# Normalised linear attention on one core: the operands between two images turned by a DMA in float16 halves, and a product in three float16 passes

## The chip, the core and the metric

The kernel runs on one core of a Trainium2 chip. A core has five engines that run side by side, each with its own instruction stream: TensorE (PE, matmuls and turns into the accumulator memory PSUM; PEld is its weight load), VectorE (DVE), ScalarE (ACT), GpSimd (POOL) and SyncE (SP, which here only issues DMAs). They meet only at semaphores. The metric is the device time of one execution in microseconds (us), the median of several runs.

## What is computed

For each of 16 images with 256 channels and 64 x 64 = 4096 positions, the reference normalises over groups of eight channels, then does

```
qkv = einsum('oc,bcn->bon', w_qkv, x_normalised)
q, k, v = relu(q), relu(k), v                  # rows 0, 1, 2 of each triple
kv  = einsum('bnc,bnv->bcv', k, [v, 1])        # sum over all positions of an image
out = einsum('bnc,bcv->bnv', q, kv)
out = out[:-1] / (out[-1] + 1e-5)
y   = batchnorm(einsum('oc,bcn->bon', w_proj, out));  return x + y
```

All is float32. The kernel keeps that accuracy by writing a float32 operand as a float16 high half plus a float16 low half and multiplying in three passes (high x high, high x low, low x high).

## The kernel before

An image is cut in eight groups of 512 positions, 128 groups in all. The program is written as a row of *slots*, one for each group; a slot has two halves (i = 0 and i = 1), one for each 256 positions. Each engine's stream is a loop over slots s and halves i, so the order on each engine is the order of these loops; only semaphores tie them.

In half slot (s, i) PE does, for the group s: `keys` (12 matmuls), and `sums` of the half before (12 matmuls, which add the outer product of the keys and x over all positions of the image into two PSUM banks); for the group s - QLAG: `queries` (12); for the group s - OLAG: `outputs` (6 matmuls twice as wide). QLAG is 9 slots and OLAG 11. The lag is there because the queries of an image need weights that depend on the sums over that whole image: the query weights are scaled by the sums of the keys, and the value and output projections are folded, with the summed outer product, into one matrix per image, `mt`.

Around the slots where one image ends (s a multiple of eight), the stages between the images are written into the same streams. "Turned" means transposed, 128 x 128 at a time:

- DVE `sums_out` (L524): the sums of the keys, their reciprocals `rks`, one half of the scaled outer product `kx` and the scaled query weights `wqs`. ACT `sums_out` (L326) does the other half of `kx`. The next image's first `sums` waits until both have read PSUM.
- PE `turn_sums` (defined behind L674), in half (s, 1): four turns of `kx` into PSUM bank 6 and four of `wqs` into bank 4, as float32. Bank 6 belongs to `outputs` and bank 4 to `queries`, so both turns wait until DVE has read out the half slot just before: `finish` (L521, adds the output to x) for bank 6, `q_lo` (L511, the low half of the scaled queries) for bank 4.
- ACT `queries_weights` (L333) and DVE `turned` (L539, L541) copy the turned operands out of PSUM, the query weights as halves `wq`.
- PE `product` (L696), in half (s + 1, 0): four float32 matmuls `kxt` x `pvt` into bank 7; ACT (L337) and DVE (L545) split the result in the halves `mt`. `outputs` of half i = 1 writes bank 7, so PE waits there for DVE's `mt` (L672).

Beside that, in every half slot ACT does the high half of the queries, the relu of the keys (L302), the float16 cast of x (L296, i = 0) or the bias (L306, i = 1) and the relu of the queries (L312). DVE does the denominators (L502, L505), `finish`, the low half of the keys (L497), `q_lo`, and for i = 0 the statistics of a group ten slots ahead (`channel_stats`, L446). In three half slots of each image (from s = 5, i = 1) DVE also does one of three `group_stats` stages; POOL's `normalise` (L263) of the next image waits for the last. POOL's L268 makes the low half of x. SP issues, in each slot and in this order: the load of a group (L205), the store of one (L212), the DMA turn of the queries (`turn_q`, L228) and of x (`turn_x`, L220). All DMAs are on one queue. Each of the two turns is of one float16 tile of 128 x 2048, sixteen blocks of 128 x 128.

Of the kernel before, what the change touches and what calls it, by code (L numbers as in the profile page):

```python
# [11 lines left out]
P = 128  # L12
# [7 lines left out]
def attention_program(nc, x, w_qkv, w_proj, gamma, beta, bn_mean, bn_var, out):  # L20
# [10 lines left out]
    LIFT = 2.0 ** 15  # L31

# [4 lines left out]
    QLAG = NCH + 1  # L37
    OLAG = NCH + 3
    LEAD = OLAG
# [10 lines left out]
    with ctx:  # L50
# [24 lines left out]
        kx = sb("kx", [P, H, H, P])  # L75
        kxt = sb("kxt", [P, H, C])
        mt = sb("mt", [P, 2, H, 2, C], F16)
        wnq = sb("wnq", [P, H, C])
        wqs = sb("wqs", [P, H, C])
        wq = sb("wq", [P, 2, 2, H, C], F16)  # L80
        wkh = sb("wkh", [P, H, C], F16)
        wkl = sb("wkl", [P, H, C], F16)
        pvt = sb("pvt", [P, H, C])
# [87 lines left out]
        s_kx0 = sem("s_kx0")  # L171
        s_kx1 = sem("s_kx1")
        s_wqs = sem("s_wqs")
        s_kxT = sem("s_kxT")
        s_kxt = sem("s_kxt")
        s_wqT = sem("s_wqT")
        s_wqh = sem("s_wqh")
        s_wql = sem("s_wql")
# [19 lines left out]
        def _(sp):  # L198
# [32 lines left out]

            sp.dma_start(w3[:, :, :], wqkv_d).then_inc(s_w3, 16)
# [3 lines left out]
            for s in range(NC + OLAG + 1):  # L236
                if s + LEAD < NC:
                    load(s + LEAD)
                if 0 <= s - OLAG - 1 < NC:
                    store(s - OLAG - 1)  # L240
                if 0 <= s - QLAG - 1 < NC:
                    turn_q(s - QLAG - 1)
                if s + 1 < NC:
                    turn_x(s + 1)
            sp.wait_ge(s_store, 16 * NC)
# [30 lines left out]
        def _(act):  # L276
# [49 lines left out]
            def sums_out(b):  # L326
                act.wait_ge(s_sum, 2 * NCH * (b + 1))
                act.wait_ge(s_rks, b + 1)
                A.activation(kx[:, 0], ps_sum(0)[:, :, 0:P], ACT.Copy, scale=rks[:, 0:1]).then_inc(s_kx0, 1)

            def queries_weights(b):
                act.wait_ge(s_wqT, b + 1)
                A.copy(wq[:, b % 2, 0], ps_two(4)).then_inc(s_wqh, 1)  # L333

            def product_hi(b):
                act.wait_ge(s_m, b + 1)
                A.copy(mt[:, b % 2, :, 0, :], ps_two(7)).then_inc(s_mhi, 1)  # L337
# [3 lines left out]
            for s in range(NC + OLAG):  # L341
                for i in range(2):
# [6 lines left out]
                    if s and s % NCH == 0 and s <= NC:  # L349
                        if i == 0:  # L350
                            sums_out(s // NCH - 1)
                        else:
                            queries_weights(s // NCH - 1)
                    if s > 1 and s % NCH == 1 and s <= NC + 1 and i == 1:
                        product_hi(s // NCH - 1)
                    if i == 0 and s + 1 < NC:
                        split_hi(s + 1)
                    if s == 0 and i == 0:
                        act.wait_ge(s_wt, 3)
                        A.copy(pvt[:, :, :], ps_two(7)).then_inc(s_wthi, 1)  # L360
# [4 lines left out]
                    if i == 1 and s % NCH == NCH - 2 and s + 2 < NC:  # L365
                        group_std(s // NCH + 1)
                    if 0 <= uq < 2 * NC:
# [3 lines left out]
        def _(dve):  # L371
# [55 lines left out]
            def vectors():  # L427
# [11 lines left out]
                step(V.tensor_scalar(rho[:, :], rr[:, :], rallinv[:, 0:1], KAPPA, ALU.mult, ALU.mult))  # L439
# [84 lines left out]
            def sums_out(b):  # L524
                dve.wait_ge(s_sum, 2 * NCH * (b + 1))
                V.tensor_scalar_max(ksum[:, :], ps[:, 0:H, P], TINY).then_inc(s_ksum, 1)
# [3 lines left out]
                dve.wait_ge(s_rks, b + 1)  # L530
                V.tensor_scalar(kx[:, 1], ps_sum(1)[:, :, 0:P], rks[:, 1:2], None, ALU.mult).then_inc(s_kx1, 1)
                dve.wait_ge(s_ksum, 2 * b + 2)
                for h in range(H):
                    V.tensor_scalar(wqs[:, h, :], wnq[:, h, :], ksr[:, h:h + 1], None,
                                    ALU.mult).then_inc(s_wqs, 1)

            def turned(b):
                dve.wait_ge(s_kxT, b + 1)
                V.tensor_copy(kxt[:, :, :], ps_two(6)).then_inc(s_kxt, 1)  # L539
                dve.wait_ge(s_wqh, b + 1)  # L540
                V.tensor_tensor(wq[:, b % 2, 1], ps_two(4), wq[:, b % 2, 0], ALU.subtract).then_inc(s_wql, 1)  # L541

            def product_lo(b):
                dve.wait_ge(s_mhi, b + 1)
                V.tensor_tensor(mt[:, b % 2, :, 1, :], ps_two(7), mt[:, b % 2, :, 0, :], ALU.subtract  # L545
                                ).then_inc(s_mlo, 1)
# [15 lines left out]
            for s in range(NC + OLAG + 1):  # L562
                for i in range(2):
# [11 lines left out]
                    if s == 0 and i == 0:  # L575
                        vectors()
                        channel_stats(NCH)
                    if s == 0 and i == 1:
                        channel_stats(NCH + 1)
                    if s and s % NCH == 0 and s <= NC:  # L580
                        if i == 0:
                            sums_out(s // NCH - 1)
                        else:
                            turned(s // NCH - 1)
                    if s > 1 and s % NCH == 1 and s <= NC + 1 and i == 1:
                        product_lo(s // NCH - 1)
                    if i == 0 and s + LEAD - 1 < NC:
# [7 lines left out]
        def _(pe):  # L595
# [27 lines left out]
            def sums(u):  # L623
# [19 lines left out]
            def queries(u):  # L643
                g, i = divmod(u, 2)
                b, j = divmod(g, NCH)
                if j == 0 and i == 0:
                    pe.wait_ge(s_wql, b + 1)
                if u >= 2:
                    pe.wait_ge(s_qlo, u - 1)
                x_hi, x_lo = xsp[:, g % SR, 0], xsp[:, g % SR, 1]  # L650
                for n in range(2):
                    at = slice((2 * i + n) * P, (2 * i + n + 1) * P)
                    q_out = ps_q(u)[:, n, :]
                    for h in range(H):
                        T.matmul(q_out, x_hi[:, h, at], wq[:, b % 2, 0, h, :], start=(h == 0), stop=False)  # L655
                        T.matmul(q_out, x_hi[:, h, at], wq[:, b % 2, 1, h, :], start=False, stop=False)  # L656
                        last = T.matmul(q_out, x_lo[:, h, at], wq[:, b % 2, 0, h, :], start=False, stop=(h == H - 1))  # L657
# [105 lines left out]
```

## Time and profile before

| what | us |
|---|---|
| median of 3 runs (1494.09 to 1495.91) | 1495.65 |
| the profiled execution's own time | 1496.29 |
| its span, first to last instruction | 1494.5 |
| PE busy | 1414.8 |
| DVE, ACT, POOL busy | 949.3, 885.9, 468.4 |
| mean granted TensorE clock | 0.987 |

A matmul row's duration holds the pipeline's latency too; what a matmul costs in a stream is the distance from one start to the next. In the timelines, a bracket gives the idle time before an instruction and what ended it.

### The profile page before, as it was taken

Reading aid. Unit: us, or ns where it says so; the run is one execution under the profiler, and the core shown is the slowest. Engines: PE = TensorE matmul, PEld = TensorE weight load, DVE = VectorE, ACT = ScalarE, POOL = GpSimd, SP = SyncE. Lnnn points to the kernel's source line nnn. Section 1 sums busy time; section 2 is a strip of 40 time slices with the busy share of each in tenths; the row PEclk is TensorE's granted clock in tenths of the full one; section 3 lists DMA queues with packets and bytes.
Section 4 is the critical chain, followed back from the end, with each engine's and each line's share of the span. In section 5 each row is a group of like instructions: output and inputs, shape, how many; then the busy total and the mean of one; then the engine's idle time right before and its main releaser. Section 6 shows DMA issues by size and latency. Waiting matters only on the chain.

```text
span 1494.5 us, 29390 instructions
## 1 busy us (share of the span) xinstructions
PE 1414.8 (95%) x11028; PEld 1091.5 (73%) x11028; DVE 949.3 (64%) x2257; ACT 885.9 (59%) x2246; POOL 468.4 (31%) x391
## 2 busy tenths in 40 slices
PE   3899999999999999999999999999999999999987
PEld 2777777777777777777777777777777777777754
DVE  5557667576675656667576666666657666664465
ACT  2466565665656656666665656656565665656663
POOL 2543333233333223333232323323323333323200
PEclk8999999999999999999999999999999999999999
DMA  6779788787978968888787878978788787866667
GB/s 211 157 155 211 184 188 194 171 200 173 204 184 187 208 158 192 185 201 189 173 207 166 199 183 190 204 169 201 175 192 196 176 206 170 184 127 142 141 147 164
DMA packets 603886, 271.42 MB, mean 182 GB/s; under 512 B 537696, under 2 KB 537952, under 8 KB 603744
## 3 DMA queue, kind: packets, MB, share of 16 engines
q1 hardware_dynamic: 602384, 269.27, 79.4%
q8 instruction: 88, 1.44, 0.4%
q10 hardware_dynamic: 1360, 0.27, 0.1%
q14 instruction: 54, 0.44, 0.1%
HBM read 68.16 MB, written 67.11 MB: 91 GB/s over the span
## 4 chain that ended last, share of the span: by engine, by line
PE 82%; DVE 9%; ACT 5%; DMA 2%; issue 1%; POOL 1%; SPq 0%; ACTq 0%; DVEq 0%
PE ps L672 7%; PE ps L618 7%; PE ps L620 7%; PE ps L619 7%; PE ps L673 7%; PE ps L674 7%; PE ps L657 7%; PE ps L656 7%; PE ps L655 7%; PE ps L638 6%; PE ps L640 6%; PE ps L639 6%; DVE late L511 2%; DVE klo L497 2%; PE ps L696 2%; ACT khi L302 2%
## 5 line engine op out<-in xcount | busy, mean ns | idle before, releaser
L268 POOL TENSOR_TENSOR xsp<-xn,xsp 128x1024 f16<-128x1024 f32 x128 | 272.5, 2129 | 810.4 <-ACT xsp L296 810.4
L497 DVE SCALAR_TENSOR_TENSOR klo<-ps,khi 128x512 f16<-128x512 f32 x256 | 177.1, 692 | 284.6 <-ACT khi L302 284.5
L312 ACT ACTIVATE ps<-ps 128x256 f32<-128x256 f32 x512 | 191.0, 373 | 218.6 <-PE ps L657 218.6
L321 ACT ACTIVATE late<-ps,rden 128x256 f16<-128x256 f32 x512 | 215.0, 471 | 175.8 <-DVE rden L505 175.1
L618 PE MATMUL ps<-wkh,xsp 128*128 128x256 f16 x1024 | 280.2, 274 | 12.4 <-POOL xsp L268 12.3
L638 PE MATMUL ps<-xt,khi 128*128 128x258 f16 x1024 | 279.9, 273 | 6.2 <-DVE klo L497 4.8
L657 PE MATMUL ps<-wq,xsp 128*128 128x256 f16 x1024 | 281.8, 275 | 0.0
L656 PE MATMUL ps<-wq,xsp 128*128 128x256 f16 x1024 | 281.4, 275 | 0.0
L655 PE MATMUL ps<-wq,xsp 128*128 128x256 f16 x1024 | 281.0, 274 | 0.0
L640 PE MATMUL ps<-xt,klo 128*128 128x258 f16 x1024 | 280.9, 274 | 0.0
L620 PE MATMUL ps<-wkh,xsp 128*128 128x256 f16 x1024 | 280.2, 274 | 0.0
L619 PE MATMUL ps<-wkl,xsp 128*128 128x256 f16 x1024 | 280.2, 274 | 0.0
L639 PE MATMUL ps<-xt,khi 128*128 128x256 f16 x1024 | 278.8, 272 | 0.0
L263 POOL TENSOR_SCALAR xn<-xs,gneg,grstd 128x512 f32<-128x512 f32 x256 | 194.8, 772 | 111.8 <-DVEq L491 92.0
L511 DVE SCALAR_TENSOR_TENSOR late<-ps,rden,late 128x256 f16<-128x256 f32 x512 | 222.1, 476 | 2.8 <-ACT late L321 2.4
L302 ACT ACTIVATE khi<-ps 128x512 f16<-128x512 f32 x256 | 152.9, 597 | 108.6 <-PE ps L620 108.6
L672 PE MATMUL ps<-late,mt 128*128 128x512 f16 x512 | 196.8, 384 | 9.8 <-DMA late<-late 5.2
L521 DVE SCALAR_TENSOR_TENSOR xs<-ps,oscale,xs 128x512 f32<-128x512 f32 x256 | 192.0, 750 | 18.7 <-PE ps L674 18.3
L502 DVE TENSOR_SCALAR lifted<-den,deps 128x2 f32<-128x2 f32 x256 | 77.2, 301 | 197.0 <-ACT ps L312 193.9
L673 PE MATMUL ps<-late,mt 128*128 128x512 f16 x512 | 196.3, 383 | 0.0
L674 PE MATMUL ps<-late,mt 128*128 128x512 f16 x512 | 196.1, 383 | 0.0
L306 ACT ACTIVATE xs<-xs,obias 128x512 f32<-128x512 f32 x256 | 170.3, 717 | 0.0
(96 smaller groups left out, 1753.0 us busy)
## 6 DMA issues: line engine op xcount, KB each, us to landing
xs<-in_x SPq DMA_DIRECT2D x128, 512.0 KB, 4.4
out<-xs SPq DMA_DIRECT2D x128, 512.0 KB, 2.9
xt<-xsp SPq DMA_TRANSPOSE x128, 4.8
late<-late SPq DMA_TRANSPOSE x128, 4.5
late<-in_L_conv_w_qkv SPq DMA_DIRECT2D x1, 768.0 KB, 5.4
late<-in_L_conv_w_proj ACTq DMA_DIRECT2D x1, 256.0 KB, 5.6
bn<-in_L_conv_bn_gamma ACTq DMA_DIRECT2D x1, 1.0 KB, 7.8
bn<-in_L_conv_bn_beta ACTq DMA_DIRECT2D x1, 1.0 KB, 9.0
```

The lines of the kernel that those rows point to most:

```text
L618: T.matmul(k_out, x_hi[:, h, at], wkh[:, h, :], start=(h == 0), stop=False)
L619: T.matmul(k_out, x_hi[:, h, at], wkl[:, h, :], start=False, stop=False)
L620: last = T.matmul(k_out, x_lo[:, h, at], wkh[:, h, :], start=False, stop=(h == H - 1))
L638: T.matmul(ps_sum(h), kh, ones, start=(first and n == 0), stop=False)
L639: T.matmul(ps_sum(h)[:, :, 0:P], kh, lo, start=False, stop=False)
L640: last = T.matmul(ps_sum(h), kl, ones, start=False, stop=(final and n == 1))
L655: T.matmul(q_out, x_hi[:, h, at], wq[:, b % 2, 0, h, :], start=(h == 0), stop=False)
L656: T.matmul(q_out, x_hi[:, h, at], wq[:, b % 2, 1, h, :], start=False, stop=False)
L657: last = T.matmul(q_out, x_lo[:, h, at], wq[:, b % 2, 0, h, :], start=False, stop=(h == H - 1))
L672: T.matmul(ps[:, 6 + i, :], mt[:, b % 2, h, 0, at], q_high, start=(h == 0), stop=False)
L673: T.matmul(ps[:, 6 + i, :], mt[:, b % 2, h, 0, at], q_low, start=False, stop=False)
L674: last = T.matmul(ps[:, 6 + i, :], mt[:, b % 2, h, 1, at], q_high, start=False, stop=(h == H - 1))
```

## The change

Six things are done together.

1. The turns on PE go. ACT and DVE write the scaled outer product and the scaled query weights as float16 halves into one tile `bx`, 128 x 2048 (ACT the high halves, four instructions, DVE the low halves, four). SP turns that tile by one DMA per image into `by` (two buffers), of the same form as `turn_x`. `queries` and `product` read `by` directly; the copies out of PSUM after the turns go.
2. `product` is three float16 passes: twelve matmuls of 256 columns in place of four float32 ones. `pvt` is kept as two halves. A power of two, SPLIT, keeps the halves in range.
3. QLAG goes from 9 to 10, OLAG from 11 to 12. `product` moves from the half (s + 1, 0) to (s + 2, 0), and with it ACT's and DVE's split of it.
4. SP issues the load of a slot last in place of first; the lead of loads stays at 11 groups. The new turn stands behind `turn_x` and ahead of that load.
5. DVE's `channel_stats` moves from half 0 to half 1.
6. ACT's cast of x stands ahead of the work between images.

```
-    QLAG = NCH + 1
-    OLAG = NCH + 3
-    LEAD = OLAG
+    QLAG = NCH + 2
+    OLAG = NCH + 4
+    LEAD = NCH + 3
...
+            def turn_between(b):
+                sp.wait_ge(s_kxlo, H * (b + 1))
+                sp.wait_ge(s_wqlo, H * (b + 1))
...
+                sp.dma_start_transpose(by[:, b % 2].rearrange("p t l i h c -> p (t l i h) c"),
+                                       bx[:, :, :, :, :, :].rearrange("p t l i h c -> p (t l i h c)")
+                                       ).then_inc(s_by, 16)
...
         @block.scalar
...
-                A.activation(kx[:, 0], ps_sum(0)[:, :, 0:P], ACT.Copy, scale=rks[:, 0:1]).then_inc(s_kx0, 1)
+                if b:
+                    act.wait_ge(s_by, 16 * b)
+                for h in range(H):
+                    A.activation(bx[:, 0, 0, :, h, :], ps_sum(h)[:, :, 0:P], ACT.Copy,
+                                 scale=rks[:, h:h + 1]).then_inc(s_kxhi, 1)
...
         @block.vector
...
-                V.tensor_scalar(kx[:, 1], ps_sum(1)[:, :, 0:P], rks[:, 1:2], None, ALU.mult).then_inc(s_kx1, 1)
...
+                for h in range(H):
+                    dve.wait_ge(s_kxhi, H * b + h + 1)
+                    V.scalar_tensor_tensor(bx[:, 0, 1, :, h, :], ps_sum(h)[:, :, 0:P], rks[:, h:h + 1],
+                                           bx[:, 0, 0, :, h, :], ALU.mult, ALU.subtract).then_inc(s_kxlo, 1)
...
-                    if i == 0 and s + LEAD - 1 < NC:
+                    if i == 1 and s + LEAD - 1 < NC:
                         channel_stats(s + LEAD - 1)
...
         @block.tensor
...
                 if first and b:
-                    pe.wait_ge(s_kx0, b)
-                    pe.wait_ge(s_kx1, b)
+                    pe.wait_ge(s_kxlo, H * b)
...
                 if j == 0 and i == 0:
-                    pe.wait_ge(s_wql, b + 1)
+                    pe.wait_ge(s_by, 16 * (b + 1))
...
             def product(b):
-                pe.wait_ge(s_kxt, b + 1)
+                pe.wait_ge(s_by, 16 * (b + 1))
...
+                        T.matmul(m_out, kxt[:, 0, i, h, :], pvt[:, 0, i, :], start=(i == 0), stop=False)
+                        T.matmul(m_out, kxt[:, 0, i, h, :], pvt[:, 1, i, :], start=False, stop=False)
+                        last = T.matmul(m_out, kxt[:, 1, i, h, :], pvt[:, 0, i, :], start=False, stop=(i == H - 1))
```

On PE before, where an image ends: the turns of `kx` and `wqs` stand between the last matmul of `sums` and the `queries` of the half slot.

```order
L640 MATMUL ps<-xt,klo 128x258
L604 MATMUL ps<-ident,kx 128x128 x4
L604 MATMUL ps<-ident,wqs 128x128 x4
L655 MATMUL ps<-wq,xsp 128x256
L656 MATMUL ps<-wq,xsp 128x256
```

There the turns go; nothing is put in their place. One slot after the old place of the product, PE now has this (`by` is the turned tile, L659 the last matmul of `sums`, L675 the first of `queries`).

```order
L659 MATMUL ps<-xt,klo 128x258
L707 MATMUL ps<-pvt,by 128x256
L708 MATMUL ps<-pvt,by 128x256
L709 MATMUL ps<-pvt,by 128x256
...
L675 MATMUL ps<-by,xsp 128x256
```

So the product reads what the DMA wrote, and stands directly ahead of the first queries that need the same tile.

On ACT before, the two half slots at an image's end: L302 is the keys' relu, L329 and L333 the work between the images, L296 the cast of x, L312 the queries' relu.

```order
L302 ACTIVATE khi<-ps 128x512
L329 ACTIVATE kx<-ps,rks 128x256
L296 CAST xsp<-xn 128x1024
L312 ACTIVATE ps,den<-ps 128x256 x2
L321 ACTIVATE late<-ps,rden 128x2x128 x2
L302 ACTIVATE khi<-ps 128x512
L333 CAST wq<-ps 128x512
L306 ACTIVATE xs<-xs,obias 128x512 x2
```

The same place on ACT now, with the lines of the changed kernel.

```order
L314 ACTIVATE khi<-ps 128x512
L308 CAST xsp<-xn 128x1024
L344 ACTIVATE bx<-ps,rks 128x2x128 x2
L350 ACTIVATE bx<-wnq,ksr 128x2x128 x2
L324 ACTIVATE ps,den<-ps 128x256 x2
L333 ACTIVATE late<-ps,rden 128x2x128 x2
L314 ACTIVATE khi<-ps 128x512
L318 ACTIVATE xs<-xs,obias 128x512 x2
```

The cast of x moved ahead, all four high halves are written in the first half slot, and the second holds nothing of the work between images.

On DVE now, the same place: L543 to L546 are the sums of the keys, L549 and L555 the low halves, L463 the statistics of a group.

```order
L543 TENSOR_SCALAR ksum<-ps 128x2
L545 RECIPROCAL rks<-ksum 128x2
L546 TENSOR_TENSOR ksr<-ksum,rho 128x2
L549 SCALAR_TENSOR_TENSOR bx<-ps,rks,bx 128x2x128 x2
L555 SCALAR_TENSOR_TENSOR bx<-wnq,ksr,bx 128x2x128 x2
L519 TENSOR_SCALAR lifted<-den,deps 128x2
L522 RECIPROCAL rden<-lifted 128x2
L538 SCALAR_TENSOR_TENSOR xs<-ps,oscale,xs 128x512
L514 SCALAR_TENSOR_TENSOR klo<-ps,khi 128x512
L528 SCALAR_TENSOR_TENSOR late<-ps,rden,late 128x2x128 x2
L463 BN_STATS bst<-xs 128x6 x2
```

The statistics, which stood behind the work between images in the first half slot, now close the second.

## Rows read from the trace of the kernel before

**Rows 1.** The page's head and part 1: busy time, share, instructions.
```profile
span 1494.5 us, 29390 instructions
PE 1414.8 (95%) x11028; PEld 1091.5 (73%) x11028; DVE 949.3 (64%) x2257; ACT 885.9 (59%) x2246; POOL 468.4 (31%) x391
```
**Rows 2.** The waits: who waited for whom, us in total, times, longest.
```profile
PE ps L604 <- DVE late L511: 22.5, 15, 1.6
PE ps L604 <- DVE xs L521: 9.2, 15, 0.9
```
**Rows 3.** Timeline of PE, end of image 8: start, us, engine, line, operation.
```profile
789.49 0.27 PE L618 MATMUL ps<-wkh,xsp 128*128 128x256 f16 x1
...
792.13 0.27 PE L655 MATMUL ps<-wq,xsp 128*128 128x256 f16 x1
...
794.73 0.27 PE L618 MATMUL ps<-wkh,xsp 128*128 128x256 f16 x1
...
797.26 0.27 PE L640 MATMUL ps<-xt,klo 128*128 128x258 f16 x1
798.12 0.63 PE L604 MATMUL ps<-ident,kx 128*128 128x128 f32 x4 [0.59 <-DVE xs L521]
800.32 0.63 PE L604 MATMUL ps<-ident,wqs 128*128 128x128 f32 x4 [1.58 <-DVE late L511]
800.79 0.27 PE L655 MATMUL ps<-wq,xsp 128*128 128x256 f16 x1
...
805.07 0.27 PE L618 MATMUL ps<-wkh,xsp 128*128 128x256 f16 x1
...
807.71 1.89 PE L696 MATMUL ps<-pvt,kxt 128*128 128x256 f32 x8
809.43 0.27 PE L655 MATMUL ps<-wq,xsp 128*128 128x256 f16 x1
...
815.88 0.27 PE L657 MATMUL ps<-wq,xsp 128*128 128x256 f16 x1
816.31 0.39 PE L672 MATMUL ps<-late,mt 128*128 128x512 f16 x1 [0.16 <-DVE mt L545]
```
**Rows 4.** Timeline of PE: the turns at the end of images 0, 1 and 14.
```profile
89.61 0.60 PE L604 MATMUL ps<-ident,kx 128*128 128x128 f32 x4
...
169.34 0.63 PE L604 MATMUL ps<-ident,kx 128*128 128x128 f32 x4 [0.59 <-DVE xs L521]
...
1337.56 0.63 PE L604 MATMUL ps<-ident,kx 128*128 128x128 f32 x4 [0.59 <-DVE xs L521]
```
**Rows 5.** Stretches of an image: PE, PEld, DVE, ACT, POOL busy, clock, DMA share, GB/s.
```profile
190.00:279.00 89.00, 86.67 (x672) 66.50 (x671) 57.74 (x138) 53.83 (x139) 29.19 (x24) 0.98 0.82 186
816.00:905.00 89.00, 86.67 (x687) 67.47 (x686) 58.15 (x140) 54.86 (x140) 29.22 (x24) 1.00 0.82 191
1262.00:1352.00 90.00, 87.68 (x681) 67.50 (x679) 54.55 (x131) 54.54 (x139) 29.22 (x24) 0.98 0.72 155
```
**Rows 6.** Timeline of DVE, then ACT, end of image 8.
```profile
792.24 0.87 DVE L511 SCALAR_TENSOR_TENSOR late<-ps,rden,late 128x256 f16<-128x256 f32 x2
793.21 0.17 DVE L528 RECIPROCAL rks<-ksum 128x2 f32<-128x2 f32 x1
...
793.47 0.48 ACT L329 ACTIVATE kx<-ps,rks 128x256 f32<-128x256 f32 x1 [1.87 <-DVE rks L528]
793.84 1.04 ACT L296 CAST xsp<-xn 128x1024 f16<-128x1024 f32 x1
```
**Rows 7.** Line L220, the DMA turn of x, over the whole program.
```profile
DMA to landing us min/median/max: 4.2/4.8/6.6
```
**Rows 8.** Timeline of PE behind the last keys: first queries of two half slots.
```profile
1421.27 0.27 PE L655 MATMUL ps<-wq,xsp 128*128 128x256 f16 x1
...
1438.94 0.27 PE L655 MATMUL ps<-wq,xsp 128*128 128x256 f16 x1
```
**Rows 9.** Timeline of DVE and POOL, before image 9 is normalised.
```profile
772.06 1.28 DVE L446 BATCH_NORM_STATS2 bst<-xs 128x6 f32<-128x512 f32 x2
...
779.39 1.52 POOL L263 TENSOR_SCALAR xn<-xs,gneg,grstd 128x512 f32<-128x512 f32 x2 [5.62 <-DVEq L491]
```

More of the change, by code:

```diff
@@ L244, in _ @@
                     turn_x(s + 1)
+                if s and s % NCH == 0 and s <= NC:
+                    turn_between(s // NCH - 1)
+                if s + LEAD < NC:
+                    load(s + LEAD)
             sp.wait_ge(s_store, 16 * NC)
@@ L348, in _ @@
                         k_hi(u)
[L349 to L355, printed above, removed]
                     if i == 0 and s + 1 < NC:
                         split_hi(s + 1)
+                    if s and s % NCH == 0 and s <= NC and i == 0:
+                        sums_out(s // NCH - 1)
+                        queries_weights(s // NCH - 1)
                     if s == 0 and i == 0:
                         act.wait_ge(s_wt, 3)
-                        A.copy(pvt[:, :, :], ps_two(7)).then_inc(s_wthi, 1)
+                        A.activation(pvt[:, 0], ps_two(7), ACT.Copy, scale=SPLIT).then_inc(s_wthi, 1)
                     if i == 1 and 0 <= s - 2 < NC:
@@ L366, in _ @@
                         group_std(s // NCH + 1)
+                    if s > 2 and s % NCH == 2 and s <= NC + 2 and i == 0:
+                        product_hi(s // NCH - 1)
                     if 0 <= uq < 2 * NC:
@@ L577, in _ @@
                         channel_stats(NCH)
+                        projection_lo()
                     if s == 0 and i == 1:
                         channel_stats(NCH + 1)
[L580 to L585, printed above, removed]
+                    if s and s % NCH == 0 and s <= NC and i == 0:
+                        sums_out(s // NCH - 1)
+                        queries_weights(s // NCH - 1)
+                    if s > 2 and s % NCH == 2 and s <= NC + 2 and i == 0:
                         product_lo(s // NCH - 1)
-                    if i == 0 and s + LEAD - 1 < NC:
+                    if i == 1 and s + LEAD - 1 < NC:
                         channel_stats(s + LEAD - 1)
@@ L654, in queries @@
                     for h in range(H):
[L655 to L657 removed]
+                        T.matmul(q_out, x_hi[:, h, at], wq[:, 0, h, :], start=(h == 0), stop=False)
+                        T.matmul(q_out, x_hi[:, h, at], wq[:, 1, h, :], start=False, stop=False)
+                        last = T.matmul(q_out, x_lo[:, h, at], wq[:, 0, h, :], start=False, stop=(h == H - 1))
                 last.then_inc(s_q, 1)
@@ L729, in _ @@
                     if 0 <= s - OLAG < NC:
[L730 to L732 removed]
+                        if s % NCH == 2 and i == 1:
                             pe.wait_ge(s_mlo, min(s // NCH, B))
```

93 lines of the change are left out of this document (41 added, 52 removed).

## The prediction

> **What bounds the kernel now.** I read the page's head first: PE is busy 95% of the span, DVE, ACT and POOL much less [rows 1]. So time comes from two places: PE's own work, and the 80 us in which it waits. The waits say where: the two largest of PE in the middle of the program stand ahead of the turns, for DVE's low half of the queries (22.5 us) and for its `finish` (9.2 us) [rows 2]. The timeline of PE at one image's end shows what that means for the clock on the wall [rows 3]. An ordinary half slot is 794.73 - 789.49 = 5.24 us, of which queries and outputs take 794.73 - 792.13 = 2.60 and keys and sums 2.64. At the image's end the last matmul of sums starts at 797.26 (the next could start 0.11 later, at 797.37), but the queries start at 800.79: 3.42 us for the turns and their two waits. The product takes 809.43 - 807.71 = 1.72. At 816.31 PE waits for `mt`: 0.43 after the matmul ahead where 0.11 is usual, so 0.32.
>
> There is a second cost there. Queries and outputs behind the turns take 805.07 - 800.79 = 4.28 us in place of 2.60: matmuls run at half distance, 1.2 GHz in place of 2.4. It is not at every image: of 13 stretches of one image each between 190 and 1352 us, five show a mean granted clock of 0.98 and the others 1.00 [rows 5]. So 1.68 us, five times.
>
> From image 1 to image 14 the turns come 1337.56 - 169.34 = 1168.2 us apart, 89.86 for each of the 13 images [rows 4]. Sixteen half slots of 5.24 are 83.84, and 3.42 + 1.72 + 0.32 = 5.46 more are 89.30. The rest, 0.56, is the half clock in four of these 13 (4 x 1.68 / 13 = 0.52; the fifth falls behind the last of these turns). The view is closed: PE's own stream and these pieces are the whole time in the middle.
>
> **The change, part by part.**
>
> *Turns on PE.* They go, and with them the two waits: 3.42 us at each image's end. Nothing stands in that place now, so PE goes straight on. The half clock appears only right behind these gaps; with the gaps gone I take it as gone: 5 x 1.68 = 8.4. Bounds: 0 to 8.4, perhaps a little below zero if it comes back elsewhere.
>
> *Product.* Twelve float16 matmuls of 256 columns; the queries show the same shape, 12 in 1.30 us (2.60 less six of double width, which take as long). I take 1.31 for 1.72: 0.41 gained. The wait for `mt` (0.32) should go too: ACT and DVE now split the product in the half slot in which it is made, where it was a half slot later, and PE does keys, sums and queries before it needs bank 7.
>
> So an ordinary image's end gains 3.42 + 0.41 + 0.32 = 4.15. There are 14 of these (images 1 to 14): 58.1 us.
>
> *The split, and what waits for it.* PE's first `sums` of the next image now waits until DVE has written both low halves. In rows of image 8: `rks` is there at 793.38, ACT's `kx` started at 793.47 and takes 0.48 [rows 6]. ACT's cast of x (1.04) now runs ahead, in the 1.87 in which ACT waited for `rks`, and costs nothing. Two high halves end at about 794.4; DVE follows each by one instruction. Its like is `q_lo`, 0.87 for two [rows 6]: done by about 794.95. PE wants it when it has done queries, outputs and keys: 794.73 + 1.31 = 796.04 [rows 3]. Cover 1.1 us; I cost the wait at nothing. If each of the four took 0.3 us more, it would show. On the cheap side nothing is to be had here. Behind it ACT and DVE write the four halves of the weights (about 0.8 and 0.9 us by the same rows, to about 795.9); queued behind them are the queries' relu on ACT and the denominators on DVE, which before ran late at this place too, because of the work that now is gone from both in the next half slot.
>
> *The DMA.* SP issues it behind `turn_x`, at about 797.4. PE reads it at the product, two slots and 2.64 after 789.49: at 813.1. Cover 15.7 us. The trace has no `by`, but `turn_x` is of the same form: 4.2 to 6.6 us to landing [rows 7]. Bounds 4.2 and 6.6, both hidden; I take 4.8. If the cover were gone, it would cost 67 us (14 x 4.8). The queue also carries the load and the other turns: the DMA engines are busy for 0.82 of an image [rows 5], and one turn more in 16 adds some 0.04 of the shorter image; queued behind the wait of SP are only the load, ten groups ahead, and the next slot's store.
>
> This is where the Trainium skill speaks against the change. Its page "VectorE: DVE Perf Modes", section "The three transpose paths", gives 390 ns for a 128 x 128 turn on TensorE and 1309 ns by DMA, and its rules for kernel authors say to use TensorE where PSUM will do as destination. Sixteen blocks of 1309 one after the other are an estimate of 20.9 us, which is 5.2 past the cover, and 14 x 5.2 = 73 would eat the whole gain: about 1498. The trace doesn't agree that blocks add up so: sixteen of them land in 4.8 [rows 7].
>
> *Statistics in the other half.* 1.28 us of DVE [rows 9] move from half 0 to half 1; in three half slots of an image they now meet a stage of `group_stats`. Before, two of these stages were without it. A half slot of DVE then has some 5.5 us of work against PE's 5.24; the excess passes to the next half. POOL's `normalise` starts later by about 1.1 us, and it waited for that stage 5.62 already [rows 9]; x is needed a slot later. Cost nothing, bound 0 to 1.3 an image.
>
> *One slot more.* The program has one slot of keys and sums more at the start (2 x 2.64 = 5.28), one of queries and outputs more at the end (2 x 2.60 = 5.20) and one full slot less (10.48): 0, bound 0 to 2 if the two run at another engine's pace.
>
> *Start and end.* At image 0 the turns cost about 1.0 us without waits [rows 4], the product gains 0.4; the half slots there are half as long and the split's cover with them, so I take 0.5. At the last image, first queries of two half slots four apart stand 1438.94 - 1421.27 = 17.67 us apart [rows 8]. Four halves of 2.60 and a product of 1.31 are 11.7; `finish` still ends late ahead of the product, so I keep 1.8 of waits: a gain of 4.2.
>
> *Sum.* 58.1 + 8.4 + 0.5 + 4.2 = 71.2. The profiled execution took 1496.29 us, of which 1494.5 is the span [rows 1]; that is 0.6 above the median of the runs. 1496.3 - 71.2 = 1425.1; for small waits that I can't see I add 1: 1426.
>
> **The rivals.**
>
> *The half clock stays* (it comes from something else than the gaps): five times 1.68 remain, 1434. For it: no row shows why only five images of 14 have it. Against it: all five stand right behind the turns.
>
> *The split takes the turns' place*: the wait for the low halves outlasts its cover of 1.1 us by one to two, at 15 ends. 1426 + 15 to 30: about 1448 at the middle, 1441 at one us. For it: four instructions in a chain over two engines. Against: the rows give 1.1 us of slack.
>
> *DVE and ACT were catching up in PE's gaps*: the gaps let engines that had fallen behind recover, and with DVE's three crowded halves PE meets them late, by up to 1.3 us in each, 14 x 3 x 0.7 = 29: about 1455. Against: DVE is busy 58 of 89 us [rows 5].
>
> *The turn lands late* (the other side): PE waits at the product for `by`. It decides from the point where landing passes 15.7 + 71/14 = 20.8 us after the issue: from there on the kernel is slower than before. That needs the queue to pass transfers one after the other: four turns of 6.6 [rows 7] end to end are 26.4, counted from `turn_x` at 794.9 they end at 821.3, 8.2 us late; 14 x 8.2 = 115, so 1426 + 115 = 1541. Against: no turn of 128 took over 6.6 to landing with the same neighbours. The Trainium skill's page "VectorE: DVE Perf Modes" stands on this side, with its 1498 above; the trace doesn't.
>
> *It doesn't do what it says*: another semaphore (DVE's `finish`, L521) holds PE at the same place all the same, and the time stays at 1496. Nothing is turned into banks 6 and 4 there now, so I give it next to nothing.
>
> **How the numbers follow.** The forecast has 0.60, the half clock 0.13, the split 0.12, the crowded halves 0.09, the late turn 0.04, no effect 0.02. The forecast's own range is 1421 to 1431; with the half clock (to 1436) and most of the split's case (to 1446) it holds over 8 in 10: 1420 to 1446. A difference of under 0.2%, 3 us, could not be told from none. Faster 0.94, same 0.02, slower 0.04.
>
> **What would show it.** In the new profile: no turns (L604) behind the first few; PE's largest waits all at start and end; from one product to the next 85.2 us in place of 89.9; a granted clock of 1.00 in the middle; `by` landing in 4 to 7 us, long before the product; twelve matmuls of the product in 1.31 us; no idle time ahead of `mt`. The forecast is wrong if PE waits at the first sums for DVE's `bx` (the split), at the product for the DMA (the late turn), or if the keys' low half ends PE's waits in half slots with statistics (the crowded halves).

## The result, and the profile after

The changed kernel takes 1428.26 us (median of 4 runs, 1427.39 to 1428.49) against 1495.78 for the kernel before (4 runs beside it): a ratio of 0.9558, 95% interval [0.9545, 0.9570]. It is 4.4% faster; 1426 was forecast. The profiled execution took 1428.27 us.

The head of the page answers to [rows 1]. PE's share rose from 95% to 97%: it lost 36 us of work and 32 us of idle time. DVE has 43 us more than before, and that is no new work: `lifted`, `ksr` and `gdev` (L491, a step of `group_stats`) took 23.1, 18.6 and 14.4 us more for the same number of instructions, which the last section comes back to.

```profile
span 1426.5 us, 29279 instructions
PE 1379.2 (97%) x10964; PEld 1071.4 (75%) x10964; DVE 992.4 (70%) x2242; ACT 886.3 (62%) x2278; POOL 473.2 (33%) x391
```

The waits (who waited for whom: us in total, times, longest) answer to [rows 2]. The 22.5 and 9.2 us ahead of the turns are gone. Between 190 and 1350 us the view has no wait of PE at all; a start that is late by less than some 0.3 does not show in it, since a matmul's row lasts 0.27 where its distance to the next is 0.11. What is left lies at the start, where the first `xsp` alone is 10.2, and in the last 70 us. The waits for `bx` are the split's, at the ends of images 0 and 1.

```profile
PE ps L638 <- POOL xsp L280: 11.2, 3, 10.2
...
PE ps L657 <- DVE klo L514: 6.0, 2, 4.0
PE ps L692 <- DMA late<-late: 5.2, 5, 3.2
...
PE ps L657 <- DVE bx L549: 1.4, 2, 0.8
```

The stretches, now 85 us each, answer to [rows 5] (PE, PEld, DVE, ACT and POOL busy, clock, DMA share, GB/s). PE is busy for all of both stretches, at a granted clock of 1.00; the DMA engines are at 0.93, where they were at 0.82.

```profile
275.00:360.00 85.00, 85.00 (x684) 66.46 (x683) 61.30 (x139) 55.02 (x142) 29.55 (x24) 1.00 0.93 200
...
870.00:955.00 85.00, 85.00 (x684) 66.48 (x683) 61.30 (x139) 54.81 (x143) 29.53 (x24) 1.00 0.94 204
```

The timeline of PE around the end of image 9, one image further on, answers to [rows 3]; images count from 0. A half slot is 845.28 - 840.04 = 5.24, as before. Queries follow sums with nothing between. The first sums of the next image start 0.14 behind the last keys, where 0.11 is usual: they are late by some 0.03. The product takes 865.00 - 863.69 = 1.31 and starts 0.11 behind the matmul ahead.

```profile
840.04 0.27 PE L638 MATMUL ps<-wkh,xsp 128*128 128x256 f16 x1
...
845.28 0.27 PE L638 MATMUL ps<-wkh,xsp 128*128 128x256 f16 x1
...
846.49 0.27 PE L640 MATMUL ps<-wkh,xsp 128*128 128x256 f16 x1
846.63 0.28 PE L657 MATMUL ps<-xt,khi 128*128 128x258 f16 x1
...
863.58 0.27 PE L659 MATMUL ps<-xt,klo 128*128 128x258 f16 x1
863.69 0.27 PE L707 MATMUL ps<-pvt,by 128*128 128x256 f16 x1
...
865.00 0.27 PE L675 MATMUL ps<-by,xsp 128*128 128x256 f16 x1
```

The new DMA, by its line, answers to [rows 7]:

```profile
L238 SPq DMA_TRANSPOSE by<-bx x16: 1862/2639/3743, 92.7 to 1355.9; - x16
...
DMA to landing us min/median/max: 4.3/4.8/6.5
```

Where the time went, by the first matmul of the product of the first and of the last image (before at 93.42 and 1430.57, after at 100.99 and 1366.12):

| stretch | before | after | difference |
|---|---|---|---|
| start of the span to image 0's product | 93.42 | 100.99 | +7.57 |
| image 0's product to image 15's | 1337.15 | 1265.13 | -72.02 |
| image 15's product to the end | 63.93 | 60.38 | -3.55 |
| span | 1494.5 | 1426.5 | -68.0 |

Of the 7.57, 5.28 is the slot of keys and sums that now runs ahead of the product. The same slot falls away between the products of images 14 and 15, so 72.02 - 5.28 = 66.74 of the middle is gain.

### The profile page after: what moved, and what is told of

Same layout as the page of the kernel before. It is cut to its first block, busy times and chain, and to the rows that moved or that the text cites. A ratio compares the mean times of both kernels' runs of the same rounds, so it can differ in the third digit from the quotient of the medians.

```text
span 1426.5 us, 29279 instructions
## 1 busy us (share of the span) xinstructions
PE 1379.2 (97%) x10964; PEld 1071.4 (75%) x10964; DVE 992.4 (70%) x2242; ACT 886.3 (62%) x2278; POOL 473.2 (33%) x391
## 4 chain that ended last, share of the span: by engine, by line
PE 85%; DMA 1%; ACT 1%; DVE 1%; issue 0%; ACTq 0%
PE ps L692 7%; PE ps L675 7%; PE ps L676 7%; PE ps L677 7%; PE ps L694 7%; PE ps L693 7%; PE ps L657 7%; PE ps L659 7%; PE ps L658 7%; PE ps L638 7%; PE ps L639 7%; PE ps L640 7%; DMA late<-late 1%; PE ps L707 0%; PE ps L708 0%; PE ps L709 0%
## 5 line engine op out<-in xcount | busy, mean ns | idle before, releaser
L333 ACT ACTIVATE late<-ps,rden 128x256 f16<-128x256 f32 x512 | 214.5, 470 | 258.0 <-DVE rden L522 258.0
L659 PE MATMUL ps<-xt,klo 128*128 128x258 f16 x1024 | 280.9, 274 | 0.0
L675 PE MATMUL ps<-by,xsp 128*128 128x256 f16 x1024 | 278.8, 272 | 0.9 <-DVE late L528 0.9
L677 PE MATMUL ps<-by,xsp 128*128 128x256 f16 x1024 | 279.1, 273 | 0.0
L676 PE MATMUL ps<-by,xsp 128*128 128x256 f16 x1024 | 279.0, 272 | 0.0
L275 POOL TENSOR_SCALAR xn<-xs,gneg,grstd 128x512 f32<-128x512 f32 x256 | 200.1, 791 | 129.3 <-DVEq L508 109.5
L519 DVE TENSOR_SCALAR lifted<-den,deps 128x2 f32<-128x2 f32 x256 | 100.3, 392 | 121.4 <-ACT ps L324 118.3
```

Of the source, the lines that this page charges most:

```text
L659: last = T.matmul(ps_sum(h), kl, ones, start=False, stop=(final and n == 1))
L675: T.matmul(q_out, x_hi[:, h, at], wq[:, 0, h, :], start=(h == 0), stop=False)
L676: T.matmul(q_out, x_hi[:, h, at], wq[:, 1, h, :], start=False, stop=False)
L677: last = T.matmul(q_out, x_lo[:, h, at], wq[:, 0, h, :], start=False, stop=(h == H - 1))
```

## The experiments

Each was timed beside the kernel before, whose median was 1494.29 in the first four, 1494.57 in the next four and 1494.86 in the last two. All times are compared through the ratio.

**The split, the DMA and the three passes, without the added slot.** The product and the queries come one slot earlier, as in the kernel before:

```
-    QLAG = NCH + 2
-    OLAG = NCH + 4
+    QLAG = NCH + 1
+    OLAG = NCH + 3
```

and `product`, `product_hi` and `product_lo` move from (s + 2, 0) to (s + 1, 0).

> The changed kernel with the lag of queries and outputs taken back by one slot (9 and 11), the product and its split one slot earlier; the DMA turn stays. Theory (the slot more is what hides the turn): the turn is issued some 3.9 us ahead of where PE now wants it and lands 4.3 to 6.5 us after issue, so PE waits about 1.4 us at each image's end: 1428 + 14 x 1.4 = 1448, and the half clock may come back at some images. Rival (the turn is short enough to be hidden anyway, the lag is not needed): 1428 within 3.

Measured: 1445.39 us, ratio 0.9675 [0.9660, 0.9690]. The wait stands where it was expected (waits of PE):

```profile
PE ps L707 <- DMA by<-bx: 17.0, 14, 4.2
```

The period is about 86.1 (85.5 to 86.9). So, with the rest of the change in place, the added slot is worth the difference of the ratios, 0.0117 or 17.5 us, as much as this wait. The theory of the cover holds in its number too: the changed kernel has 14.3 us from the issue to the product at image 9, less one slot of 10.5 is 3.8, and a landing of 4.8 leaves a wait of 1.0. Without those of the first image (4.2) and the last (2.8), the waits are 10.0 over 12 images, 0.84 each, from 0.43 to 1.52; at two images the view shows none.

**The added slot alone.** The kernel before, with its turns on PE, its float32 product, QLAG 10 and OLAG 12, SP's new order and the statistics in half 1; the product comes a slot later:

```
-    QLAG = NCH + 1
-    OLAG = NCH + 3
-    LEAD = OLAG
+    QLAG = NCH + 2
+    OLAG = NCH + 4
+    LEAD = NCH + 3
...
-                    if i == 0 and s + LEAD - 1 < NC:
+                    if i == 1 and s + LEAD - 1 < NC:
                         channel_stats(s + LEAD - 1)
```

> The kernel before with the lag alone: queries 10, outputs 12, loads last on SP, statistics in half 1, the product and its split one slot later. The turns stay on PE in float32, in the same half slot. Theory (the gain comes from the turns and their two waits, which a lag does not touch): the waits of 0.6 and 1.6 us ahead of the turns stay, the half clock stays; only the wait ahead of mt (0.32) goes, and the start loses some 3 us as in the changed kernel: 1495 within 4. Rival (the lag is the main part): 1445 or less.

Measured: 1498.35 us, ratio 1.0031 [1.0019, 1.0043]: a little slower. Its waits ahead of the turns, to be held against [rows 2]:

```profile
PE ps L604 <- DVE late L511: 22.5, 15, 1.6
PE ps L604 <- DVE xs L521: 16.2, 15, 2.0
```

A longer lag alone takes no wait away, since the turns stand behind the same half slot's queries and outputs; the wait for `finish` grew by 7 us. DVE's statistics now close the half slot ahead, and what DVE does behind them up to that `finish` comes some 0.5 us later against PE than in the kernel before. That is the likely reason; no run tests it in this kernel.

**The turns placed elsewhere.** The kernel above, with the float32 turns still on PE, but behind the outputs of their half slot, and the copies out of PSUM at the start of the next slot:

```
                         outputs(2 * (s - OLAG) + i)
+                    if s and s % NCH == 0 and s <= NC and i == 1:
+                        turn_sums(s // NCH - 1)
```

The two lines are taken out where they stood, ahead of `product` and `queries`.

> As the lag alone, but the float32 turns on PE stand behind the outputs of their half slot, where both PSUM banks should be free, and the copies out of PSUM at the start of the next slot. No DMA turn, float32 product. Theory (most of the gain is the waits and the half clock that follows them, the turns' own work is about 1.26 us an image and the product's 0.41): an image takes 83.84 + 1.26 + 1.72 = 86.8 in place of 85.2, so 1428 + 14 x 1.6 = 1451, no half clock in the middle. Rival (the turns' work itself, or new waits for the copies, keep the cost): 1470 or more.

Measured: 1452.86 us, ratio 0.9724 [0.9705, 0.9742], with a period of 86.89. Waits, the turns at the end of an image, and a stretch of an image:

```profile
PE ps L602 <- DVE late L510: 4.0, 13, 1.1
```

```profile
952.86 0.60 PE L602 MATMUL ps<-ident,kx 128*128 128x128 f32 x4
953.69 0.63 PE L602 MATMUL ps<-ident,wqs 128*128 128x128 f32 x4 [0.24 <-DVE late L510]
954.16 0.27 PE L616 MATMUL ps<-wkh,xsp 128*128 128x256 f16 x1
```

```profile
870.00:957.00 87.00, 86.76 (x691) 67.90 (x689) 62.57 (x140) 54.06 (x141) 29.23 (x24) 1.00 0.84 194
```

This is the study's main finding. Without a DMA and without a split, with the turns put where DVE has had time to read out the banks, and a slot more of lag so that the queries can come later, 0.0276 of the whole gain of 0.0442 is there: some 62%. Against the run above it 22.5 + 16.2 - 4.0 = 34.7 us of waits went, and the half clock, six times there, is gone from the middle: 6 x 1.68 = 10.1. Together 44.8, and the times differ by 45.5. The sum is rough: one of the six stretches is twice as long as the others, and up to image 0's product the run above is 2.3 us shorter. What the changed kernel has beyond that is 86.89 - 85.21 = 1.68 an image (the same figure as the half clock's by chance). Of this 0.41 is the product, and the turns take 954.16 - 952.86 = 1.30 there. Not all of the 1.30 is PE's own work: the `wqs` turns still wait for `q_lo`, and eight turns at the distance that others of them have, 0.11, would be 0.9.

**The product alone.** The kernel before, with `pvt` and the copy of the turned `kx` as float16 halves and three passes:

```
-                        last = T.matmul(ps_two(7)[:, h, :], kxt[:, g, h * P:(h + 1) * P], pvt[:, g, :],
-                                        start=(g == 0), stop=(g == H - 1))
+                        at = slice(h * P, (h + 1) * P)
+                        T.matmul(ps_two(7)[:, h, :], kxt[:, 0, g, at], pvt[:, 0, g, :], start=(g == 0), stop=False)
+                        T.matmul(ps_two(7)[:, h, :], kxt[:, 0, g, at], pvt[:, 1, g, :], start=False, stop=False)
+                        last = T.matmul(ps_two(7)[:, h, :], kxt[:, 1, g, at], pvt[:, 0, g, :],
+                                        start=False, stop=(g == H - 1))
```

> The kernel before with one part alone: the product in three float16 passes (the turned operand and the projection split in halves out of PSUM; DVE does one subtraction of 0.69 us more for each image). Theory (the product's work is all on PE's path): 16 x 0.41 = 6.6 us less, 1489 within 2. Rival (it ends in another wait, ahead of mt or of the turns): 1496 within 1.

Measured: 1481.07 us, ratio 0.9918 [0.9902, 0.9934], 8 us better than expected. The ordinary period fell by 0.42, from 89.35 to 88.93: 6.7 us over 16 images, as expected. In the two traced executions the rest is the clock: of the images in the middle one shows a lower granted clock, where it was five before. Four times 1.68 is another 6.7, and from the first product to the last the traces differ by 1337.15 - 1324.22 = 12.9. That the 13.2 between the medians come about in the same way is not shown. The clocks of the other executions spread, from 0.990 to 0.996 here and from 0.986 to 0.993 in the nine of the kernel before beside it, and here a higher clock did not go with a shorter span (1478.0 at 0.993, 1479.7 at 0.996).

```profile
459.00:549.00 90.00, 87.68 (x699) 67.90 (x698) 60.37 (x143) 55.85 (x144) 30.30 (x25) 1.00 0.85 189
549.00:638.00 89.00, 86.68 (x685) 67.17 (x684) 58.24 (x138) 54.29 (x136) 27.67 (x24) 0.98 0.82 189
```

And this with the waits at the turns unchanged:

```profile
PE ps L614 <- DVE late L513: 22.5, 15, 1.6
...
PE ps L614 <- DVE xs L523: 9.2, 15, 0.9
```

So the gaps of the turns are not enough for the half clock; with the same gaps it came five times or once, in one traced execution of each kernel. This run does not tell whether the float32 matmuls of the product matter in themselves or only shift the time at which things happen.

**The float16 cast of x put back.** In the changed kernel ACT casts x ahead of the work between the images; here behind it, as before:

```
-                    if i == 0 and s + 1 < NC:
-                        split_hi(s + 1)
                     if s and s % NCH == 0 and s <= NC and i == 0:
                         sums_out(s // NCH - 1)
                         queries_weights(s // NCH - 1)
+                    if i == 0 and s + 1 < NC:
+                        split_hi(s + 1)
```

It tests a reading of the changed kernel's timeline. The low halves were to have 1.1 us of cover. On DVE and POOL at the end of image 9:

```profile
844.23 0.17 DVE L545 RECIPROCAL rks<-ksum 128x2 f32<-128x2 f32 x1
844.32 1.47 DVE L546 TENSOR_TENSOR ksr<-ksum,rho 128x2 f32<-128x2 f32 x1
845.71 0.86 DVE L549 SCALAR_TENSOR_TENSOR bx<-ps,rks,bx 128x256 f16<-128x256 f32 x2
```

```profile
843.64 2.13 POOL L280 TENSOR_TENSOR xsp<-xn,xsp 128x1024 f16<-128x1024 f32 x1 [5.30 <-ACT xsp L308]
```

A tiny instruction, two values on each partition, takes 1.47 us, where its like before (L529) took 0.14; it ends at 845.79, just behind POOL's at 845.77. POOL's starts when ACT's cast is done, and that cast was moved ahead. So the low halves of the sums are ready at 845.71 + 0.86 = 846.57, and PE's first sums start at 846.63, some 0.03 late: the cover is used up.

> The changed kernel with one part undone: ACT's cast of x stands behind the work between images again. In the changed kernel the cast ahead starts POOL's low half of x so that it runs over DVE's small product ksr, which then takes 1.47 us in place of 0.14 and ends as POOL does. Theory (DVE's small operations on SBUF stand still while POOL's runs; the first sums of the next image have no slack left because of it): ksr takes 0.14 at each image's end, the low halves are there 1.2 us earlier against PE, and the time is the same, 1428 within 2, as PE waited 0.04 only. Rival 1 (ksr is long for another reason, its wait or the reciprocal ahead): it stays at 1.4. Rival 2 (a later cast delays x and PE): 1435 or more.

Measured: 1431.12 us, ratio 0.9577 [0.9560, 0.9593], 1 us above the expected range. The line of `ksr` (ns, shortest, median, longest), in this run and in the changed kernel:

```profile
L546 DVE TENSOR_TENSOR ksr<-ksum,rho x16: 140/141/143, 87.4 to 1355.7; 128x2 f32<-128x2 f32 x16
```

```profile
L546 DVE TENSOR_TENSOR ksr<-ksum,rho x16: 140/1467/1471, 88.6 to 1353.5; 128x2 f32<-128x2 f32 x16
```

The reading holds: away from POOL's instruction it takes 0.14 again. PE's first sums now stand 0.72 behind the low halves and start on time. But that was worth only 0.03 an image, and a wait at another place costs more: the period is 85.34, 0.13 longer. The product starts 0.28 behind the last matmul of sums, where 0.11 is usual, and DVE's `finish`, which empties the product's bank, ends just 0.14 ahead of it. On PE, then on DVE, at image 9:

```profile
865.06 0.27 PE L659 MATMUL ps<-xt,klo 128*128 128x258 f16 x1
865.34 0.27 PE L707 MATMUL ps<-pvt,by 128*128 128x256 f16 x1
```

```profile
864.45 0.75 DVE L538 SCALAR_TENSOR_TENSOR xs<-ps,oscale,xs 128x512 f32<-128x512 f32 x1
```

It is so at every image from 2 to 13. The 0.17 less the 0.03 saved is 0.14, as much as the period grew but for 0.01. PE counts as busy all the while, for the reason given with the waits above. The run is 3 us slower than the changed kernel, with intervals of the ratios that just meet.

**A second turn of the same tile**, into a spare tile that nobody reads, behind the first:

```
+                if b:
+                    sp.wait_ge(s_spare, 16 * b)
+                sp.dma_start_transpose(spare[:, :, :, :, :, :].rearrange("p t l i h c -> p (t l i h) c"),
+                                       bx[:, :, :, :, :, :].rearrange("p t l i h c -> p (t l i h c)")
+                                       ).then_inc(s_spare, 16)
...
+                    act.wait_ge(s_spare, 16 * b)
```

> The changed kernel with the DMA turn between images done twice, the second time into a spare tile that nothing reads, directly behind the first on SP. Theory (two slots of cover and a queue with room: the DMA engines are at 0.92 of an image, one turn more is some 0.035): PE doesn't wait, 1428 to 1431; loads land some 3 us later behind it and DVE's statistics wait for them. Rival (the queue is at its limit): PE waits for the turned x or queries at each image's end, 14 x 2 to 3 us: 1456 to 1470.

Measured: 1430.23 us, ratio 0.9563 [0.9541, 0.9586], not to be told from the changed kernel's. The period is 85.23, so this DMA costs nothing in the middle, and a second one neither, although the DMA engines were at 0.93.

**The statistics in half 0 throughout**, as in the kernel before:

```
-                    if i == 1 and s + LEAD - 1 < NC:
+                    if i == 0 and s + LEAD - 1 < NC:
                         channel_stats(s + LEAD - 1)
```

> The changed kernel with one part undone: DVE's statistics of a group stand in half 0 again, with the load as in the changed kernel. Theory (that part is there because the load is issued last on SP, behind the turn between images; DVE would wait for it at each image's end, but PE has some 2.8 us of slack to the keys' low half): 1428 to 1433, DVE waiting 2 to 4 us for the load at image ends. Rival 1 (the wait reaches PE): 14 x 1.5, 1449. Rival 2 (without the crowded half slots the start is quicker and nothing else changes): 1424.

Measured: 1432.73 us, ratio 0.9586 [0.9569, 0.9602]. DVE now waits for loads 21 times (6 times, 8.9 us, in the changed kernel):

```profile
DVE bst L463 <- DMA xs<-in_x: 31.9, 21, 6.2
...
PE ps L657 <- DVE klo L514: 13.0, 6, 5.2
```

The period is 85.18: in the middle DVE's slack takes these waits, and PE's first sums of an image start 0.50 behind the low halves, so that the 0.03 of the changed kernel is gone too. At the start DVE's slack does not take them, and PE meets the low half of the keys late: the first product is at 106.20 in place of 100.99.

**The start.** One more load ahead, and the statistics of the first eight slots in half 0:

```
-            for g in range(LEAD):
+            for g in range(LEAD + 1):
                 load(g)
...
-                if s + LEAD < NC:
+                if s < XR - LEAD - 1:
+                    load(s + LEAD + 1)
+                elif XR <= s + LEAD < NC:
                     load(s + LEAD)
...
-                    if i == 1 and s + LEAD - 1 < NC:
+                    if i == (0 if s < NCH else 1) and s + LEAD - 1 < NC:
```

> The changed kernel with the start mended: one group more is loaded ahead until the ring of 24 is full, and the statistics stay in half 0 for the first eight slots. Theory (the forecast's missing 2 us are lost at the start, where DVE's statistics in half 1 keep PE waiting 2.0 us for the keys' low half at 76.6 and the half clock follows for 1.7): 1428.3 - 3.7 = 1424.5, no idle PE of over 1 us between 70 and 80, no half clock behind 50. Rival (the wait only moves to the next stage that is late at the start): 1428 within 1.

Measured: 1426.74 us, ratio 0.9546 [0.9526, 0.9567], 1.5 below the changed kernel with intervals that overlap. So both were run once more side by side.

> The changed kernel once more, unedited, beside the next run, so that both stand on one chip with five rounds each: 1428.3 us as before, within 0.7.

> The first image with one more load ahead and its statistics in half 0, once more. If the 1.5 us by which it was below the changed kernel are real, it stands at 1426.5 to 1427 and the two intervals of the ratios to the kernel before part; if they were chance, both stand within 0.7 us of one another. Theory for a real gain: the wait of 2.04 us for the low half of the keys at the start falls to 0.2, and the waits for the split x and its turn grow by about 1.

Measured: the changed kernel 1427.88, ratio 0.9548 [0.9535, 0.9561]; the other start 1428.54, ratio 0.9554 [0.9541, 0.9567]. The 1.5 us did not come again. The waits of the second pair show that the start is not the same from one execution to the next. First the other start (its lines are two further down), then the changed kernel, which here waits 4.2 for the low half of the keys where it waited 6.0 in its first trace, and 2.5 for the split where it was 1.4:

```profile
PE ps L659 <- DVE klo L516: 5.0, 2, 4.7
PE ps L659 <- DMA xt<-xsp: 2.4, 3, 1.2
```

```profile
PE ps L657 <- DVE klo L514: 4.2, 2, 4.0
PE ps L657 <- DVE bx L549: 2.5, 2, 1.7
```

So a shorter wait for the low half of the keys cannot be put down to the edit: the changed kernel shows one without it. The first product is at 100.10 and 101.28 with the edit and at 100.99 and 101.99 without. A gain of under 1 us at the start is possible; the times do not show it.

None of the versions beats the changed kernel.

## Why the prediction was right

*What bounds the kernel.* PE's own stream, 85.15 an image by the rows of before, is now the whole period: from image 1's product at 181.96 to image 14's at 1289.74 are 13 periods of 85.21. Before, by the same measure, they were (1347.14 - 177.25) / 13 = 89.99. Of the 0.06 beyond 85.15, 0.03 is the wait of the first sums, and the rest is the rounding of a half slot to 5.24.

*Turns and their waits, 3.42 an image.* Right. The run with the turns placed elsewhere shows that the waits are most of it: the turns take 1.30 there, some wait included.

*Half clock, 8.4 us.* Right in sum for the traced executions: five times 1.68 before, and a clock of 1.00 throughout the middle after. The reason given, that the gaps bring it, is only half shown. It is gone in every kernel in which the two waits at the turns are gone, also in the one that waits 0.4 to 1.5 us at most products for the DMA; but in the run with the float16 product alone the gaps stayed and four of the five stretches went all the same. So "gaps gone, half clock gone" holds in these traces, and "where the gaps are, the half clock follows" does not. As the cause is not known, that all of the 8.4 went is in part luck.

*Product and `mt`, 0.41 and 0.32.* Right: 1.31 us, and no wait for `mt` by PE in the middle.

*The split at no cost.* Nearly right in time, and wrong in its slack: 1.1 us of cover were counted, and there is none. The low halves end 0.06 ahead of the first sums, and these start 0.02 to 0.04 late at the ends of images 2 to 13; at images 0 and 1 PE waits 0.62 and 0.78 for `bx`. The chain was timed from rows in which its small instructions ran undisturbed; that the cast moved ahead lets POOL start at just that moment was not seen. With the cast back the low halves end 0.72 ahead of the first sums, with the statistics in half 0 it is 0.50: both parts of the change took from the cover. All that comes on top of it would be waited for at 15 images' ends, which is the rival's case.

*The DMA.* Landing in 4.8 was taken, and 4.8 is the median, 4.3 to 6.5. At image 9 SP issued it at 849.34 and it had landed by 854.38; the product wants it at 863.69, so 14.3 us of cover, where 15.7 were worked out. The run without the added slot shows that the cover is needed. The estimate of 20.9 us from the page "VectorE: DVE Perf Modes" of the Trainium skill, section "The three transpose paths", does not hold here: sixteen blocks of 128 x 128 land in 4.8 us together, and taking the turns off TensorE gained time.

*Statistics in half 1 at no cost.* Right within 0.03 an image: DVE is busy 61.3 of 85 us in an image, and PE waits for it in the middle only by the 0.03 of the split, which go when the statistics go back. The move is worth its place at the start alone, since the load now comes later: left out, it cost some 4 us, by intervals that just meet.

*Start and end.* Here is most of what was missed. The sum gave the profiled execution 1425.1, and 1 was added for small waits; it took 1428.27, so 3.2 more than the sum. The term that was mis-sized is that of the start, a gain of 0.5 us beside the slot's 5.28; up to image 0's product it was a loss of 7.57 - 5.28 = 2.3, which is 2.8 of the 3.2. From there to image 1's product the gain is 83.83 - 80.97 = 2.86 where the turns of image 1 alone were to bring 3.42: 0.6 more, and in that stretch lies the 0.78 of wait for `bx`. The 13 periods behind it gained 89.99 - 85.21 = 4.78 each, where (13 x 4.15 + 8.4) / 13 = 4.80 was worked out, 0.2 in all; the end came out 0.4 better.

Ahead of image 0's product PE waits 2.04 for the low half of the keys, where DVE's statistics in half 1 and an instruction held up to 2.09 us beside POOL stand ahead of it; 0.98 and 1.29 for turns of x; 0.62 for `bx`; and one stretch of half clock begins at 77.56. Which of them it is changes from one execution to the next: in the second trace of the same kernel the 2.04 is 0.2, `bx` is waited for 1.7, and the product comes at 101.99. So the loss is there in both, and no single one of these waits explains it in both. On DVE, and on POOL beside it:

```profile
71.16 1.29 DVE L463 BATCH_NORM_STATS2 bst<-xs 128x6 f32<-128x512 f32 x2 [0.62 <-DMA xs<-in_x]
...
73.59 2.09 DVE L485 TENSOR_SCALAR gexp<-gsum 128x32 f32<-128x32 f32 x1
75.71 0.69 DVE L514 SCALAR_TENSOR_TENSOR klo<-ps,khi 128x512 f16<-128x512 f32 x1
```

```profile
73.52 2.12 POOL L280 TENSOR_TENSOR xsp<-xn,xsp 128x1024 f16<-128x1024 f32 x1 [1.50 <-ACT xsp L308]
```

At the end the wait kept at 1.8 ahead of the last product is 1.64:

```profile
1366.12 0.27 PE L707 MATMUL ps<-pvt,by 128*128 128x256 f16 x1 [1.64 <-DVE xs L538]
```

*The rivals.* The half clock did not stay. The split outlasted its cover, but by about 0.03 us at an image's end and by 0.62 and 0.78 at the first two, where the rival had one to two at each of 15. The crowded halves cost PE no wait of their own in the middle. The turn was not late. The rival "no effect" is out with the first row of the waits.

## What to carry to other kernels

When the tensor engine waits for another engine to empty its banks, ask first whether the same work can stand one step later in its own stream: here that, with a slot more of lag, brought some 62% of the gain, and taking the work off the engine the rest. The DMA turn of a whole tile cost nothing here while its landing time (4.8 us) was covered by work already in the stream, and the added lag is what bought that cover; alone it bought nothing. Cost the start apart from the middle: what the middle hides is waited for there. And look at distances from start to start where a margin is small: a wait of 0.03 or 0.17 us an image is in no view of the waits.

## What the runs showed of the chip that was not expected

Some small DVE instructions on operands in SBUF stand still while POOL works. `ksr` goes from 0.14 to 1.47 us, `gexp` from 0.18 to 2.09, `gdev` from 0.19 to 1.77, and of the 256 of `lifted`, 128 x 2 elements, 45 took over 0.5 us in the changed kernel and 16 before, each of them ending some 0.02 us after an instruction of POOL ends. It is not so for all: the reciprocal `rks` (L545), 128 x 2 as well and directly ahead of `ksr`, took 0.17 at each of the 16 ends, beside the same instruction of POOL at 14 of them. Shortest, median and longest in ns in the changed kernel:

```profile
L519 DVE TENSOR_SCALAR lifted<-den,deps x256: 210/229/1432, 104.7 to 1411.2; 128x2 f32<-128x2 f32 x128
```

The Trainium skill's page "GPSIMD Engine Reference", section "Specifications", says that GpSimd's interface to SBUF is shared with VectorE and that instructions with two SBUF inputs are among those that contend. `ksr` has two such inputs, and the trace agrees: `ksr` took ten times its own length.

The half clock (1.2 GHz in place of 2.4) is not fixed to one cause. Waits of PE at an image's end in the middle, and stretches of half clock between images 1 and 14, in the one traced execution of each kernel:

| kernel | waits at an image's end, us | half clock |
|---|---|---|
| before | 0.59 and 1.58 | 5 times |
| added slot alone | 1.04 and 1.58 | 6 |
| float16 product alone | as before | 1 |
| turns placed elsewhere | 0.2 to 0.4 | 0 |
| without the added slot | 0.4 to 1.5, at the product | 0 |
| changed kernel | 0.02 to 0.04, at the first sums | 0 |

In the kernel before the five are 269.6 us apart each, which is three images; with the added slot alone most are two or three images apart (180.9 and 269.7). The counts are of one execution each: the 25 executions of the kernel before that were timed beside the experiments have mean clocks from 0.986 to 0.993, the traced one 0.987, so the amount of half clock changes from one to the next, and where it falls in those is not on record. What decides between five and one at the same waits stays open.
